# Four transformer layers on one core: the products with V moved between the even and the odd transposes

### What is the reference?

```python
e = jnp.einsum('bhmd,bhnd->bhmn', Q, K)     # 512 queries x 1024 keys; 64 columns a head in L0 and L3, 16 in L2
a = jax.nn.softmax(e, axis=-1)              # L2 first applies a mask
O = jnp.einsum('bhmn,bhnd->bhmd', a, V)
return O @ Wo.T + bo                        # added to x
```

### What does the change do?

On TensorE the products with V move from in front of the even transposes (and of the fills of slot 0) to behind them, in front of the fills of slot 1. The condition `products_between` is always true. On VectorE the normalisation of a finished half phase moves behind the even step's eviction and the takes of slot 0. In L2, where VectorE evicts only odd steps and slot 0 has no fill, the order on VectorE stays as it was.

```diff
+    def products_between(self, kind, i):
+
+        return True
...
+                    def products(ph, b, i):
+
+                        if i < pairs // 2:
+                            if ph[0] != "first":
+                                if i == 0:
+                                    pv_waits(before(ph), 1)
+                                pv(ph, 1, 1 - b, i, pairs // 2)
+                        else:
+                            if i == pairs // 2:
+                                pv_waits(ph, 0)
+                            pv(ph, 0, b, i - pairs // 2, pairs // 2)
...
-                            if i < pairs // 2:
-                                if kind != "first":
-                                    if i == 0:
-                                        pv_waits(before(ph), 1)
-                                    pv(ph, 1, 1 - b, i, pairs // 2)
-                            else:
-                                if i == pairs // 2:
-                                    pv_waits(ph, 0)
-                                pv(ph, 0, b, i - pairs // 2, pairs // 2)
+                            between = att.products_between(kind, i)
+                            if not between:
+                                products(ph, b, i)
                             fills_at(i, 0)
                             transposes(ph, 2 * i)
+                            if between:
+                                products(ph, b, i)
                             fills_at(i, 1)
                             transposes(ph, 2 * i + 1)
                             fills_at(i, 2)
...
+                            takes_at(i, 0)
+                            evacuate(ph, 2 * i)
                             if i == pairs // 2 - 1 and kind != "first":
                                 normalise(count(ph, 2, 0), fills_before(att, ph, names.index(("R1",)) + 1))
                             if i == pairs - 1:
                                 normalise(count(ph, 2, 1), fills_before(att, ph, names.index(("R0",)) + 1))
-                            takes_at(i, 0)
-                            evacuate(ph, 2 * i)
                             takes_at(i, 1)
                             evacuate(ph, 2 * i + 1)
```

### Where does the old version spend its time?

One profiled execution on the slowest core, in us unless ns is written; L12 is line 12 of the kernel. 1 busy time (PEld: TensorE's weight loads), 2 busy tenths in 40 slices (PEclk: granted clock), 3 DMA queues, 4 the chain that ended last, 5 costly groups with the idle time before them and its releaser, 6 DMA issues. The chain is left out here.

```text
span 2457.7 us, 41228 instructions
## 1 busy us (share of the span) xinstructions
PE 2091.6 (85%) x14394; PEld 1592.6 (65%) x14395; DVE 1253.9 (51%) x2357; ACT 963.6 (39%) x1760; POOL 319.1 (13%) x360
## 2 busy tenths in 40 slices
PE   5999999998897796589999865489999994988964
PEld 4777777776786365466665543367777773788964
DVE  5555565653223345467777752266666664421111
ACT  3545454553333113256665621255555553110100
POOL 1111111112102000001100001211121112200002
PEclk9999999999999997889999976689999996999987
DMA  2400000004425200000000002211111101402232
GB/s 68 128 10 10 10 10 10 10 10 147 162 90 155 104 1 3 29 9 1 11 10 1 3 1 96 90 39 33 35 33 34 45 24 52 176 5 98 99 113 63
DMA packets 80813, 124.45 MB, mean 51 GB/s; under 512 B 10795, under 2 KB 62003, under 8 KB 77235
## 3 DMA queue, kind: packets, MB, share of 16 engines
q1 hardware_dynamic: 63832, 100.34, 12.4%
q10 hardware_dynamic: 13056, 12.59, 1.5%
q0 software_dynamic: 3840, 10.49, 1.3%
HBM read 91.27 MB, written 32.11 MB: 50 GB/s over the span
## 5 line engine op out<-in xcount | busy, mean ns | idle before, releaser
L684 PE MATMUL psum<-ident,L_prob 128*128 128x128 f32 x3136 | 424.0, 279 | 42.8 <-ACT L_probT L887 36.6
L684 PEld LDWEIGHTS psum<-ident,L_prob 128*128 128x128 f32 x3136 | 354.7, 142 | 146.0 <-issue 68.6
L955 DVE TENSOR_REDUCE L_negmax<-psum 128x1 f32<-128x1024 f32 x256 | 301.6, 1220 | 256.1 <-PE psum L643 256.1
L825 ACT ACTIVATE L_prob<-psum,L_negmax 128x1024 f32<-128x1024 f32 x256 | 283.5, 1111 | 294.0 <-DVE L_negmax L955 294.0
L658 PE MATMUL psum<-L_probT,L_V 128*64 128x256 f32 (+2 forms) x3200 | 350.3, 391 | 0.0
L643 PE MATMUL psum<-L_K,L_Q 64*128 64x512 f32 (+1 forms) x2048 | 295.5, 417 | 13.2 <-ACT L_prob L825 7.8
L1103 DVE COPY L_probT<-psum 128x512 f32<-128x512 f32 x392 | 252.2, 684 | 70.7 <-PE psum L684 67.6
L658 PEld LDWEIGHTS psum<-L_probT,L_V 128*64 128x64 f32 (+2 forms) x3200 | 188.5, 131 | 141.6 <-issue 71.8
L887 ACT COPY L_probT<-psum 128x512 f32<-128x512 f32 x392 | 209.9, 584 | 169.1 <-PE psum L684 169.1
L643 PEld LDWEIGHTS psum<-L_K,L_Q 64*128 64x128 f32 (+1 forms) x2048 | 181.0, 187 | 75.6 <-issue 31.3
L825 ACT ACTIVATE L_prob<-L_prob,L_negmax 128x1024 f32<-128x1024 f32 x128 | 147.6, 1153 | 159.0 <-DVE L_negmax L975 159.0
(11 more groups left out here) (333 smaller groups left out, 2669.0 us busy)
## 6 DMA issues: line engine op xcount, KB each, us to landing
L3f_up_sb<-in_L3f_up SPq DMA_DIRECT2D x8, 1888.0 KB
k_ahead<-ahead_stage ACTq DMA_DIRECT2D x32, 256.0 KB, 5.2
L0f_up_sb<-in_L0f_up SPq DMA_DIRECT2D x8, 1024.0 KB
L_k_raw<-k_ahead SPq DMA_DIRECT2D x16, 512.0 KB, 3.4
L3f_down_sb<-in_L3f_down SPq DMA_DIRECT2D x8, 944.0 KB
v_ahead<-ahead_stage ACTq DMA_DIRECT2D x16, 256.0 KB, 4.2
L_mraw<-in_L_mask SPq DMA_DIRECT2D x2, 2048.0 KB, 10.1
L_V<-v_ahead SPq DMA_DIRECT2D x16, 256.0 KB, 2.7
```

The costliest lines, as they stand in the source:

```text
L684: last = nc.tensor.transpose(TR[i][:, j * P:(j + 1) * P], prob[:, s % att.probs, kt * P:(kt + 1) * P], ident[:])
L825: nc.scalar.activation(prob[:, s % att.probs, :], src, ACT.Exp, bias=negmax[:, s:s + 1], accum_out=sums[:, s:s + 1]).then_inc(prob_ready, 1)
L955: nc.vector.tensor_reduce(negmax[:, s:s + 1], SPAN[s % 2], AX_X, ALU.max, negate=True).then_inc(max_ready, 1)
```

### How fast was the old version?

| | |
|---|---|
| median of 3 executions | 2458.52 us |
| the profiled execution, time / span | 2459.47 us / 2457.7 us |
| mean granted TensorE clock | 0.925 of full speed |
| TensorE matmul busy | 2091.6 us (85%) |
| VectorE busy | 1253.9 us (51%) |
| ScalarE busy | 963.6 us (39%) |
| transposes (line 684) | 424.0 us busy, 42.8 us idle before them |
| products with V (line 658) | 350.3 us busy |
| scores (line 643) | 295.5 us busy, 13.2 us idle before them |

### Faster or slower?

The kernel now needs 0.9% more time.

The changed kernel takes 2483.28 us (median of 6 executions, 2480.32 to 2491.46), the kernel before 2463.33 us beside it (median of 6). The ratio is 1.009 with a 95% interval of 1.0072 to 1.0109: slower by about 20 us.

What follows compares the result with a forecast made beforehand. The prediction took TensorE to bound L0 and L3, and expected nothing from L2 or the normalisation. It summed 2458.5 + 5 (mode price) - 4 (returned idle time) to about 2459.5 us, range 2447 to 2476.

Steps and rivals of the forecast that it cites:

- L2: Four-head attention, 64 pairs: odd transposes wait for ScalarE's eviction wherever the products stand; no change expected.
- Where the bound was placed: Two-head attentions L0 and L3: TensorE itself is the bound, busy 446.13 of 450 and 369.44 of 370 us.
- VectorE's eviction of the even step stays hidden: VectorE's maxima and even eviction end before TensorE's scores, transposes, products and fill, by a few tenths of a microsecond.
- The price of the extra change: Even transposes, now followed by column-tiled products, take a further 0.04 us in each of 128 pairs, about 5 us.
- strongest way to a slower kernel: 128 pairs: drain of 0.17 us, or even eviction as late, costs 22 us, giving 2480 us; slower by over 0.5%: 0.22.
- What comes back: L0 and L3: part of TensorE's idle 3.9 plus 0.6 us returns, products separating fills sharing a bank; 4 us counted.
- The normalisation: On VectorE, the moved normalisation has slack; nothing expected from moving it.

### Why was the prediction wrong?

**The outcome and its main cause.** The kernel became slower by 0.9%, 2463.3 to 2483.3 us. The main cause is that the new order makes TensorE change once more in every pair between tiled and whole-array matmuls: before, scores (row-tiled), products (column-tiled), transposes (whole); now scores, transposes, products, fill. In the third of the packed attentions (L3), where TensorE is busy 369.4 of 370 us already before, that costs 0.20 us in each of the 58 pairs that have products and a fill, 11.5 of the 12.2 us by which L3 grew. With the products computed by whole-array matmuls, which takes the extra change away, the same reordering made L3 4.4 us shorter. With two changes more in each pair and no work added, a pair grew by a further 0.30 us, and the kernel came to 2524.5 us.

**Where the bound was placed: right.** The prediction said that TensorE itself bounds L0 and L3 (busy 446 of 450 us and 369.4 of 370 us). After the change it is busy 370.0 of 370 us in L3 and does 2778 matmuls there instead of 2857. That VectorE's eviction of the even step stays hidden was right too: over L0 and L3 together TensorE's transposes waited 4.3 us for it before and 2.6 us after.

**The price of the extra change: the step that failed.** The prediction named this price but put it at 0.04 us a pair, 5 us in the 128 pairs of L0 and L3. It measured 0.20 us a pair, 11.5 us in L3 alone. The 0.04 us came from comparing transposes followed by a whole-array fill (0.93 us) with transposes followed by tiled scores (0.97 us). Those two differ not only in what follows them but also in what stands in front: the 0.93 us followed tiled products and already held a price of their own. In a kernel with whole-array products, transposes with such products in front and a whole-array fill behind them take 0.87 us, so the scores behind a block cost it 0.10 us and not 0.04. The change adds 0.10 us to the even transposes (0.93 to 1.03 us), which now have tiled work on both sides, and another 0.10 us to the fill behind the products (the V projection of L3, 1.79 to 1.89 us). The second half could be read before. The timeline of the kernel before has the same output projection behind tiled products in L0 and behind transposes in L3:

```profile
423.23 1.13 PE L622 MATMUL psum<-L_wo,L_OT 128*128 128x256 f32 x4
424.20 1.04 PE L684 MATMUL psum<-ident,L_prob 128*128 128x128 f32 x8
...
1814.67 1.03 PE L622 MATMUL psum<-L_wo,L_OT 128*128 128x256 f32 x4
1815.53 1.04 PE L684 MATMUL psum<-ident,L_prob 128*128 128x128 f32 x8
```

From its start to that of the next block it is 0.97 us in the first place and 0.86 us in the second. The prediction's strongest way to a slower kernel, this same price at 0.17 us a pair and 2480 us, has the mechanism and nearly its size. That the total also fits is partly luck: its 22 us all lie in L0 and L3, while L0 grew by 1.8, L2 by 3.8 and L3 by 12.2 us.

**What comes back: right in kind, about half the size.** The prediction let 4 us return, because fills that share a bank get the products between them. In L0 that is so. Before, the transposes between two fills were too short to cover the take of the first fill, that is the copy that empties the bank (a stretch of L0, TensorE and VectorE):

```profile
406.33 1.13 PE L622 MATMUL psum<-L_wo,L_OT 128*128 128x256 f32 x4
...
407.30 1.04 PE L684 MATMUL psum<-ident,L_prob 128*128 128x128 f32 x8
407.50 0.69 DVE L1023 TENSOR_TENSOR x<-x,psum 128x512 f32<-128x512 f32 x1 [0.58 <-PE psum L622]
...
408.42 0.49 PE L551 MATMUL psum<-L_x_high,L_w_high 128*128 128x512 f32 x1
```

The Q projection could start only at 408.42, 1.12 us after the transposes, since VectorE emptied the bank until 408.19. (This is the longest of 14 such places, which lie between 0.94 and 1.12 us.) In the changed kernel the products fill that time:

```profile
406.24 1.13 PE L626 MATMUL psum<-L_wo,L_OT 128*128 128x256 f32 x4
407.21 1.04 PE L688 MATMUL psum<-ident,L_prob 128*128 128x128 f32 x8
408.18 1.95 PE L662 MATMUL psum<-L_probT,L_V 128*64 128x256 f32 x16
410.06 0.50 PE L555 MATMUL psum<-L_x_high,L_w_high 128*128 128x512 f32 x1
```

With the extra change of mode away (whole-array products in both orders), L0 became 8.7 us shorter by the new order. The 42 pairs with fills on both sides of the even transposes won 0.17 to 0.26 us each, and the 15 with one fill 0.04 us. So the return is about twice the 3.9 us of idle time that the prediction took as its upper bound. Waits of some tenths of a microsecond hide inside the modelled length of a matmul block and don't count as idle. With tiled products those 42 pairs changed by -0.06 to +0.02 us and the 15 by +0.20 us: the return nearly pays for the mode changes of L0, which ended only 1.8 us longer. L3 has no such pairs of fills to win from.

**L2: wrong by a small amount.** The prediction expected nothing. L2 grew by 3.8 us, with the products alone moved by 6.1 us. The argument was that both places of the products lie inside the interval in which the odd transposes wait for ScalarE's eviction. It holds for the pairs that have this wait: the price vanishes in it (5.77 us both times with the output projection as the fill). In 32 pairs a projection of Q, K or V makes TensorE the bound, and these grew by about 0.2 us (5.82 to 6.02 us with the V projection). In seven of the eight phases one pair also gets a new wait of 0.5 us, for VectorE's eviction of the odd transposes, which the products used to cover.

**The normalisation: right.** Moved alone it gave 2464.4 us against 2465.1 us, ratio 1.0002 (0.9982 to 1.0022). Beside the moved products it saves 1.0 us in the last pair of L0 and as much in that of L3.

**What stays open.** The two profiles also differ by 5.9 us in code that the change doesn't touch, with more time at the lower clock level. That stretch varied between 491.7 and 505.1 us over the kernels profiled here, one trace each. Whether the reordering has a part in it was not shown. Nor was the change from row tiles to column tiles priced alone.

### What carries over to other kernels?

When TensorE is the bound, count its changes between row-tiled, column-tiled and whole-array matmuls as work, and keep blocks of one mode next to each other. Moving a tiled block into the middle of whole-array work cost 0.20 us a pair here; only where it also covered a wait between two fills was that paid back. To price a change from a trace, compare the start-to-start time of the same block with different neighbours on both sides, and add up the effect on the block behind it too. A saturated engine hides short waits for a shared buffer inside its busy time, so idle time isn't an upper bound on what an order can give back.

### What did the runs show of the hardware?

- One change of TensorE's tiling mode more in a pair cost 0.20 us at the full clock, and two further ones together 0.30 us. The time shows up as longer blocks: 8 transposes take 0.87 us between whole-array blocks, 0.93 us behind tiled and before whole-array work, 0.97 us behind whole-array work and before the row-tiled scores, and 1.03 us with tiled work on both sides. None of it shows as idle time (L3 was busy 370.0 of 370 us).
- Two heads' products with 64 columns each took 1.88 us for 16 matmuls as column tiles and 3.56 us as whole-array matmuls. Tiling saves 1.68 us a pair here, far more than its changes of mode cost.
